# Heads unrolled, late FP4 codes on ScalarE's queue, down products beside the next tile's gate/up

**Trace summary.** How to read it: one execution, slowest core, us unless ns; L and a number is a source line. 1 busy time by engine, 2 the same in 40 slices (tenths; PEclk the granted TensorE clock), 3 DMA queues, 4 the chain that set the end, 5 groups by cost and what they waited for, 6 DMA issues and landing times. The chain is left out here.

```text
span 1443.2 us, 24076 instructions
## 1 busy us (share of the span) xinstructions
PE 1360.7 (94%) x8964; PEld 795.3 (55%) x8964; DVE 980.1 (68%) x2176; ACT 508.1 (35%) x1249; POOL 425.7 (29%) x302
## 2 busy tenths in 40 slices
PE   8999999968999899998999999999998499999997
PEld 6666666435666566665667666654443234343433
DVE  6443443447887688776877777738829796969693
ACT  3222222322333333332343333320001483838281
POOL 0000000003333133331333333320302391929292
PEclk9999999989999999999999999999999699999999
DMA  8555555331001100101010000268550000000000
GB/s 323 218 212 211 212 196 193 118 126 54 31 28 47 61 30 31 59 16 60 31 59 30 18 28 31 89 199 244 166 157 1 0 2 29 0 29 0 29 1 30
DMA packets 59459, 122.53 MB, mean 85 GB/s; under 512 B 4312, under 2 KB 37720, under 8 KB 52696
## 3 DMA queue, kind: packets, MB, share of 16 engines
q1 hardware_dynamic: 59352, 121.07, 24.5%
HBM read 95.89 MB, written 25.17 MB: 84 GB/s over the span
## 5 line engine op out<-in xcount | busy, mean ns | idle before, releaser
L931 POOL TENSOR_TENSOR hd_rotated<-hd_products 64x512 f32<-64x512 f32 x64 | 109.3, 1708 | 725.1 <-DVE hd_products L1116 725.1
L184 PE MATMUL psum<-hd_xt_hi,hqk_hi 128*128 128x512 f16 x512 | 195.8, 382 | 1.7 <-DVE hd_xt_lo L1090 1.7
L185 PE MATMUL psum<-hd_xt_lo,hqk_hi 128*128 128x512 f16 x512 | 195.6, 382 | 0.0
L186 PE MATMUL psum<-hd_xt_hi,hqk_lo 128*128 128x512 f16 x512 | 195.2, 381 | 0.0
L1442 POOL TENSOR_TENSOR ff_part<-ff_part 128x512 f32<-128x512 f32 x88 | 127.7, 1465 | 98.0 <-DVE ff_part L1569 97.6
L184 PE MATMUL psum<-hd_wv_hi,hd_xt_hi 128*128 128x256 f16 x512 | 140.3, 274 | 4.6 <-DVE hd_wv_lo L1095 4.6
L1471 PE MATMUL psum<-ff_xt_hi,gu 128*128 128x512 f16 x352 | 133.9, 380 | 8.2 <-DVE w_rows L1607 3.3
L185 PE MATMUL psum<-hd_wv_lo,hd_xt_hi 128*128 128x256 f16 x512 | 140.3, 274 | 0.0
L186 PE MATMUL psum<-hd_wv_hi,hd_xt_lo 128*128 128x256 f16 x512 | 140.2, 274 | 0.0
L1472 PE MATMUL psum<-ff_xt_lo,gu 128*128 128x512 f16 x352 | 133.4, 379 | 0.0
L1569 DVE SCALAR_TENSOR_TENSOR ff_part<-psum,gu_scale,ff_part 128x512 f32<-128x512 f32 x176 | 119.8, 738 | 6.2 <-ACT ff_part L1519 3.6
(11 more groups left out here) (170 smaller groups left out, 2795.0 us busy)
## 6 DMA issues: line engine op xcount, KB each, us to landing
xa_kv_t<-in_ctx_t_dram SPq DMA_DIRECT2D x16, 1024.0 KB, 5.3
xa_kv<-in_ctx_dram SPq DMA_DIRECT2D x16, 1024.0 KB, 4.8
w_rows<-in_head_weights_dram SPq DMA_DIRECT2D x12, 1024.0 KB, 7.5
z_scratch<-hd_z_hi SPq DMA_DIRECT2D x32, 256.0 KB, 2.2
z_scratch<-hd_z_lo SPq DMA_DIRECT2D x32, 256.0 KB, 2.5
w_rows<-z_scratch SPq DMA_DIRECT2D x8, 1024.0 KB, 8.0
hqk_lo<-z_scratch SPq DMA_DIRECT2D x8, 1024.0 KB, 7.7
xn<-in_x_dram SPq DMA_DIRECT2D x8, 512.0 KB, 3.8
```

What stands on the lines that cost most here:

```text
L184: pe.matmul(out, lh, rh, start=(first and i == 0), stop=False)
L185: pe.matmul(out, lh, rl, start=False, stop=False)
L186: last = pe.matmul(out, ll, rh, start=False, stop=(final and i == k - 1))
L931: pool.tensor_tensor(rotated[0:HALF, w, 0, :], products[0:HALF, w, 0, :], products[0:HALF, w, 2, :], ALU.subtract)
```

**Starting point.**

| | us |
|---|---|
| median of three runs | 1446.46 (1444.58 to 1448.53) |
| profiled execution | 1445.04 |
| its span | 1443.2 |
| TensorE matmul busy | 1360.7 (94%) |
| VectorE busy | 980.1 (68%) |
| ScalarE busy | 508.1 (35%) |
| GpSimd busy | 425.7 (29%) |
| TensorE waiting for issue at L981, the heads' scores | 9.2 in 4 waits, longest 2.9 |
| first matmul of the FFN | at 1138.8 |

**Task.**

```python
x = x + xattn(layernorm(x), ctx, ctx, wq, wk, wv, wo)   # 256 context rows + 64 own rows per sequence
x = x + attn(layernorm(x), W_Q, b_Q, ..., W_O, b_O)      # 16 heads of 128, rope, causal
x = x + ffn(layernorm(x), gate_up_packed, gate_up_scales, down_packed, down_scales)

def ffn(x, ...):                                         # I = 1408, weights are FP4 codes
    w_gu = dequant_fp4(gate_up_packed, gate_up_scales)   # a scale per 128 inputs
    w_down = dequant_fp4(down_packed, down_scales)
    gate_up = einsum('bsh,oh->bso', x, w_gu)
    h = silu(gate_up[..., :I]) * gate_up[..., I:]
    y = einsum('bsi,hi->bsh', h, w_down)
    return y / sqrt(mean(y * y, axis=-1, keepdims=True) + 1e-6)
```

**Patch.** The heads' loop over tiles is written out, and so is the FFN's. In the merge, ScalarE's DMA queue issues the codes of groups 2 and 3, and VectorE also makes the layernorm statistics of tiles 1 and 2 (each tile has its own statistics buffers). In the FFN, 9 of a tile's 44 down jobs (three matmuls each) come right after its gate/up, then the next tile's transposes, then the next tile's 22 gate/up units with the other 35 down jobs spread among them; gate/up groups rotate over five banks and the down results over three. The hidden halves have two buffers. Squares, root chains and stores of a tile move into the next tile's units, and the output is stored in parts of two blocks (2, 1 and 1 for the last tile). The diff, cut:

```diff
-            with eng.Fori(0, NT - 1) as t:
-                tile(t, False)
-            tile(NT - 1, True)
+            for t in range(NT):
+                tile(t, t == NT - 1)
...
-            def load_codes(g):
-                sp.dma_start(codes[g % 2], codes_of(gu_codes, g)).then_inc(gu_loaded[g % 2], 16)
-
...
-            load_codes(1)
+            sp.dma_start(codes[1], codes_of(gu_codes, 1)).then_inc(gu_loaded[1], 16)
...
-                    if half == 0:
-                        sp.wait_ge(gu_decoded, t - 1)
-                        load_codes(t)
...
+            for g in range(2, KD):
+                act.wait_ge(gu_decoded, g - 1)
+                act.dma_start(codes[g % 2], codes_of(gu_codes, g)).then_inc(gu_loaded[g % 2], 16)
...
+                t = b // TT
+                if b % TT == TT - 1 and t < NT - 1:
+                    dve.wait_ge(added, b + 1)
+                    layernorm(dve, t, x2[:, t * TT:(t + 1) * TT, :], xn, stat_of(stat, t), ln_step, xn_ready, by_code=True,
+                              parts=(1, 2, 3) if t == 0 else (1, 2))
...
+        early, late = range(FB - 2), range(FB - 2, FB)
+        jobs = [(i, b) for i in (0, 1) for b in early] + [(i, b) for i in (0, 1) for b in late] + [(i, b) for i in (2, 3) for b in range(FB)]
+
+
+        def jobs_at(t):
+            if t == NT - 1:
+                return jobs, None
+            first = len(early)
+            rest = jobs[first:]
+            starts = [u * len(rest) // UNITS for u in range(UNITS + 1)]
+            return jobs[:first], [rest[n:m] for n, m in zip(starts, starts[1:])]
+
+        def done_after(t, i):
+
+            _, beside = jobs_at(t)
+            return next(u for u in range(UNITS) if (i, FB - 1) in beside[u])
+
+        ROTATE = 5
+        in_order = [("x", 0, k) for k in range(KD)]
+        for t in range(NT):
+            in_order += [("p", t, u, g) for u in range(UNITS) for g in range(KD)]
+            if t < NT - 1:
+                in_order += [("x", t + 1, k) for k in range(KD)]
+        placed = [(unit, n % ROTATE) for n, unit in enumerate(in_order)]
+        placed += [(("y", t, i), ROTATE + (t * TT + i) % (8 - ROTATE)) for t in range(NT) for i in range(TT)]
+        banks = Banks(nc, ctx, "ff", placed, [])
+
...
+            def gate_up(t, u):
+                first = u % 2 * FF + u // 2 * P
+                for g in range(KD):
+                    unit = ("p", t, u, g)
+                    if u == 0:
+                        banks.wait_moved(pe, None, ("x", t, g))
+                    banks.wait_room(pe, None, unit)
+                    pe.matmul(psum_of(unit), gu[:, g, first:first + P], xt_hi[:, g, :], start=True, stop=False)
+                    banks.fills(pe.matmul(psum_of(unit), gu[:, g, first:first + P], xt_lo[:, g, :], start=False, stop=True), None, unit)
+
+            def down(t, i, b):
+                unit = ("y", t, i)
+                h_hi, h_lo = h_pairs[t % 2]
+                if b == 0:
+                    banks.wait_room(pe, None, unit)
+                if i == 0:
+                    pe.wait_ge(h_lo_done, t * FB + b + 1)
+                last = three_passes(pe, psum_of(unit), [(h_hi[:, b, block_of(i)], h_lo[:, b, block_of(i)])],
+                                    [(down_hi[:, b, :], down_lo[:, b, :])], first=(b == 0), final=(b == FB - 1))
+                if b == FB - 1:
+                    banks.fills(last, None, unit)
+
+            turn_xn(0)
+            for u in range(UNITS):
+                gate_up(0, u)
+            for t in range(NT):
+                alone, beside = jobs_at(t)
+                for i, b in alone:
+                    down(t, i, b)
+                if beside is not None:
+                    turn_xn(t + 1)
+                    for u in range(UNITS):
+                        gate_up(t + 1, u)
+                        for i, b in beside[u]:
+                            down(t, i, b)
 
         @block.scalar
         def _(act):
...
+            def square(t, i):
+                if t:
+                    act.wait_ge(squares_done, (t - 1) * TT + i + 1)
+                banks.wait_filled(act, None, ("y", t, i))
+                act.activation(junk[:, i, :], psum_of(("y", t, i)), ACT.Square, accum_out=squares[:, i:i + 1]).then_inc(squares_done, 1)
...
+                    for i in range(TT):
+                        if t and done_after(t - 1, i) in (2 * b - 1, 2 * b):
+                            square(t - 1, i)
...
+            def normalize(t, parts):
+                if 3 in parts:
+                    for k in range(KD):
+                        banks.wait_filled(dve, None, ("x", t - 1, k))
+                layernorm(dve, 0, x2[:, t * TT:(t + 1) * TT, :], xn, stat_of(stat, t), ln_step, xn_ready, by_code=True, parts=parts)
...
+            def finish(t, first, end):
+                at = slice(first, end)
+                dve.wait_ge(squares_done, t * TT + end)
+
+                def done(ins):
+                    ins.then_inc(rms_step, 1)
+                    rms_steps[0] += 1
+                    dve.wait_ge(rms_step, rms_steps[0])
+                done(dve.tensor_scalar(rms["var"][:, at], squares[:, at], 1.0 / D, RMS_EPS, ALU.mult, ALU.add))
+                inverse_root(dve, {k: v[:, at] for k, v in rms.items()}, done)
+                if t:
+                    dve.wait_ge(out_stored[first // 2], 16 * t)
+                for i in range(first, end):
+                    unit = ("y", t, i)
+                    banks.moves(dve.scalar_tensor_tensor(result[:, i, :], psum_of(unit), rms["y"][:, i:i + 1], x2[:, t * TT + i, :],
+                                                         ALU.mult, ALU.add), None, unit)
+
...
+                    for u in (2 * b, 2 * b + 1) if b < FB else ():
+                        scale_and_add(t, u)
+                        if t and u % 2 == 0 and done_after(t - 1, 1) in (u - 3, u - 2):
+                            finish(t - 1, 0, 2)
...
+                    if t == NT - 2 and b in (6, 7):
+                        normalize(t + 1, (b - 5,))
+                    if t < NT - 1 and b == 8:
+                        normalize(t + 1, (3,))
+                if t:
+                    finish(t - 1, 2, 4)
+            for first, end in ((0, 2), (2, 3), (3, 4)):
+                finish(NT - 1, first, end)
...
+        def halves_in(*tensors):
+            return tuple(a[:, 0:FB * TILE].rearrange("p (b t) -> p b t", t=TILE) for a in tensors)
...
+        h_pairs = (halves_in(flat, flat[:, FB * TILE:]), halves_in(*(w[:, :, :].rearrange("p a n -> p (a n)") for w in (wo_hi, wo_lo))))
+        result, junk = (w_rows[:, i, :].rearrange("p (b d) -> p b d", d=D) for i in range(2))
```

More of the change, by code:

```diff
@@ L190, in stat_buffers, with stat_of @@
 def stat_buffers(sb):
[L191 to L193 removed]
+    n = NT * TT
+    return {"six": sb("ln_six", [P, n, 6], F32), "meanvar": sb("ln_meanvar", [P, n, 2], F32),
+            "var": sb("ln_var", [P, n], F32), "half": sb("ln_half", [P, n], I32),
+            "y": sb("ln_y", [P, n], F32), "y2": sb("ln_y2", [P, n], F32)}
+def stat_of(stat, t):
+    return {k: v[:, t * TT:(t + 1) * TT] for k, v in stat.items()}
 HALF_TILE = 2 * P
@@ L1081, in _ @@
             act.wait_ge(zeros_set, 1)
[L1083 removed]
+            for_each_step(step)
         @block.vector
@@ L1404, in ffn_phase, with psum_of @@
         summed, silu_done, hidden_done = sem("summed"), sem("silu_done"), sem("hidden_done")
[L1406 to L1412, removed]
+        early, late = range(FB - 2), range(FB - 2, FB)
[19 more added lines that the diff above has]
+        banks = Banks(nc, ctx, "ff", placed, [])
+        def psum_of(unit):
+            return psum[:, banks.bank(None, unit), :]
         def block_of(i):
@@ L1425, in _, with store @@
         def _(sp):
[L1426 to L1432, removed]
+            def store(t, first, end):
+                for i in range(first, end):
+                    banks.wait_moved(sp, None, ("y", t, i))
+                rows = out_rows[t * TILE + first * P:t * TILE + end * P, :]
+                sp.dma_start(rows.rearrange("(b p) d -> p b d", p=P), result[:, first:end, :]).then_inc(out_stored[first // 2], 16)
+            for t in range(NT):
+                for first, end in ((0, 2), (2, 4)) if t < NT - 1 else ((0, 2), (2, 3), (3, 4)):
+                    store(t, first, end)
+            sp.wait_ge(out_stored[0], 16 * NT)
+            sp.wait_ge(out_stored[1], 16 * (NT + 1))
         @block.gpsimd
         def _(pool):
-            with nc.gpsimd.Fori(0, NT) as t:
+            for t in range(NT):
                 for b in range(FB + 2):
@@ L1439, in _ @@
                         for g in (2, 3):
[L1440 to L1443, removed]
+                            banks.wait_moved(pool, None, ("p", t, u, g))
+                        slot = slot_of(t, u)
+                        pool.tensor_tensor(part[:, slot, 0, :], part[:, slot, 0, :], part[:, slot, 1, :], ALU.add).then_inc(summed, 1)
@@ L1448, in _, with turn_xn @@
```

(108 more changed lines are left out.)

120 lines of the change are left out of this document (23 added, 97 removed).

**Forecast.** TensorE, busy 94% of the span, was taken to bound the kernel almost everywhere. Merge -20, heads -7 and FFN net -6 us made 33 us less: 1413 us expected, between 1396 and 1428.

**Effect.** The kernel needs nearly the same time, 0.39% less.

The changed kernel takes 1440.99 us (median of 7 runs, 1437.89 to 1442.72) against 1445.43 us of the kernel before on the same chips: ratio 0.9961, interval 0.9947 to 0.9974. That is 0.4% faster: some 6 us by the ratio, 4.4 us between the medians. The profiled execution has a span of 1437.2 us against 1443.2.

What follows compares the result with a forecast made beforehand.

Steps and rivals of the forecast that it cites:

- 20 in the merge: Merge: code waits of 30.7 us shrink to about 3, statistics add 11, the clock gives 2; sum -20 us.
- 7 in the heads: Heads: four waits of TensorE for issue, 9.2 us in all, go with the loop, worth -7 us.
- 6 in the FFN: FFN: -18 us from gate/up passes, less what normalization, tile changes and root chains give back; net -6 us.
- The sign: Whole kernel: faster, with a chance of 0.94, against 0.04 for slower.
- VectorE would end 17 to 20 us earlier: End of the merge: VectorE's list ends 17 to 20 us earlier, some 3 us behind TensorE's last product.
- the stretch of three gate/up passes would shrink by 18 us: FFN: three of four gate/up passes gain products beside them and shrink from 44 to 38 us each, -18.
- only 12 would be given back: FFN: 3 us for tile 0's normalization, 1 to 2 at each of three tile changes and each mid-pass root chain.
- put at 3 us: Tile 0's FFN pass: normalization, four blocks of 0.74 us, costs 3 us where VectorE is the limit.
- The fear that five banks would cost TensorE 0.8 us at every unit: FFN, strongest way to slower: 0.8 us at each of 66 units, 53 us, ending at 1460 us; slower had chance 0.04.
- 2 us forecast at the start of the FFN: End of the merge: with a short barrier wait the clock need not fall to 0.50, worth 2 us.

**Why the prediction was wrong.**

Forecast was 1413 us, 33 less: 20 in the merge, 7 in the heads, 6 in the FFN. Measured are 1441 us, some 6 less by the ratio: 1.5 in the merge and 13 ahead of it in the profiled executions, with 8.5 lost in the FFN. The sign was right, by the heads alone; 0.4% is nearer to no change, to which the prediction gave a chance of 0.02, than to the 2.3% of the forecast.

**The main cause.** What made the kernel faster is the heads' loop: with that alone written out the kernel took 1435.26 us against 1446.94 (ratio 0.9918, the whole change 0.9961). The rest of the change took some 6 us of that back. In the merge, TensorE's 24.2 us wait at the barrier was removed and a wait of 21.0 us for z put in its place, by the transfers of FP4 codes on ScalarE's queue that run beside z. In the FFN, TensorE's waits for the other engines grew from 12.2 to 21.9 us: with the old FFN behind the same heads and the same code loads the kernel took 1427.86 us, 13 us less than with the new one, and the FFN 303.4 us instead of 312.9.

**Heads: 7 us forecast, 12.6 measured** (643.3 to 630.7 us from the first transposes to the merge). The mechanism was right and the size was off: the term was taken from the four waits for issue of 9.2 us that TensorE shows at the ends of the loop's iterations, with something deducted, and had nothing for the clock. At each of the two pairs of waits (1.81 and 2.86 us, 2.00 and 2.55 us) the granted clock averaged 0.83 over ten microseconds, and 1.00 there with the loop written out; that is 3.4 us, the rest of the 12.6.

**Merge: 20 us forecast, 1.5 measured.** The step that failed was that VectorE would end 17 to 20 us earlier, "some 3 us behind TensorE's last product"; counted from the start of the merge, VectorE's end and with it the FFN's start came 1.5 us earlier. VectorE's waits for codes did fall from 37 to 7 us and the layernorm statistics moved into the merge did cost 5.5 us a tile (1058.0 to 1063.5 us for tile 1), but TensorE's last product was assumed to stay where it was. It came late, because z of tile 1's second half, issued two microseconds after the codes of group 2, took 30.6 us to land (the median of two transfers; the later one, for which TensorE waited, 41.2) instead of 9.7, and VectorE then waited 18.4 us for TensorE's products. With the codes held back until that z had landed, it took 10.2 us, the wait for z fell to 4.2 us, and the kernel took 1433.53 us. Even then the merge was only 9 us shorter than before the change, as the codes came late and VectorE waited 13.6 us for them: no order of these transfers that was tried gave the 20 us. With the codes in SyncE's queue as before, no wait for z was left and the kernel took 1452.89 us, because VectorE waited 30.5 us for codes again and carried 11 us of statistics more. The traces show the sizes: 11 KB a packet on ScalarE's queue, 1.4 KB on SyncE's, each with about a third of the DMA engines' time, while SyncE's queue moved 1.21 MB in the 14 us in which it moved 4.15 MB alone. Why the engines stood idle for the remaining 30% of the time, and whether SyncE's slow issues (12.4 us for the two transfers of z) were a cause or an effect of the slow landing, stays open. The Trainium skill, "DMA: Bandwidth & Descriptors", section "Queues, rings and completion order", says that a DMA engine takes turns between the queues that have work, a whole packet at a time. The trace agrees in so far as both queues advanced side by side, with nearly equal time, 36.3% and 34.0%; by the profile's count of packets, 888 against 103, they did not take turns one for one, and the order of single packets is not shown by any run here.

**FFN: 6 us gain forecast, 8.5 us loss measured.** The step that failed was that the stretch of three gate/up passes would shrink by 18 us and only 12 would be given back. In the profiled executions, less TensorE's own work at 0.2135 us a matmul of 512 columns (an estimate from the timeline), tile 0 lost 2.6 us more than before, tile 1 nothing, tile 2 3.2 and tile 3 2.5. Three terms of the sum were off.
- The gain was taken as 3 x 6 us, the whole difference between 44 us and 38 us of a gate/up pass. But a pass took 41 to 42 us in the kernel before (1216.9 to 1259.1), as eight banks let TensorE run ahead of VectorE and go on to the down products. A tile of the kernel before takes 74.1 us (1221.1 to 1295.3), of which 308 matmuls at 0.2135 us and 16 transposes at 0.11 us are 67.5; 2.3 us of the rest are waits at its two transitions, and only 4.3 us were to be had in a pass. In tile 1 of the new FFN the 4.3 us shrank to 1.7, but the waits grew from 2.3 to 4.9 us.
- The interruptions were mis-sized. The normalization of the next tile, four blocks in one go on VectorE, was put at 3 us and took 4.48: two blocks of 1.69 and 1.58 us, which ran beside GpSimd's additions, and two of 0.73. Behind it TensorE stopped for 4.57 us, and the granted clock averaged 0.71 over 1169 to 1179 us, 2.9 us of work. Tile 0's pass, with both its transposes and the nine down jobs behind it, took 59.5 us (1124.3 to 1183.9) where TensorE's own work is 203 x 0.2135 + 32 x 0.11 = 46.9. The root chains inside a pass (twelve small dependent steps for the inverse root, and two large ones) took 5.1 us from one scaling of gate/up to the next, against some 3.4 us of TensorE's work that five banks hold with the down products between them; the first two small steps, beside GpSimd, were 0.58 and 1.19 us of it. TensorE stopped 1.25 us at each.
- Tile 3's statistics, which lie in tile 2's pass, were not in the sum at all. TensorE's gaps of 0.9, 1.65 and 2.1 us stand at them and the normalization behind them; that tile takes 77.4 us (1258.0 to 1335.4) where tile 1 takes 74.1.

So the overlap left a full tile at 74.1 us, just what it was before. What confirms the cause: with the root chains left out, the kernel took 1425.54 us, its tile 1 71.0 us instead of 74.1 and its FFN 298.6; with all the work kept, but the chain and the normalization in pieces between the units, it took 1432.37 us and its FFN 306.5 us instead of 312.9. The fear that five banks would cost TensorE 0.8 us at every unit did not come true: without the chains the waits left over 0.5 us were four, at the normalizations and at tile 3's statistics.

**Clock: 2 us forecast at the start of the FFN.** They came: the FFN began at full clock with a barrier wait of 1.0 us. They were given back in tile 0, as above, and at the wait for z: TensorE stood from 996.8 to 1017.8 us, and the granted clock was 0.54 over 1000 to 1010 us, 0.50 over 1010 to 1020 and 0.94 over 1020 to 1030. The Trainium skill, "TensorE: Matmul & The Clock Gate", section "Part 1: The HAM clock gate", says that the clock is set by how busy TensorE has been; these two stretches agree, 0.50 (1.2 GHz) in the long wait for z and a mean of 0.71 between the two levels after the 4.57 us stop.

**What to carry to other kernels.**

When a late load is moved to an idle queue, ask what is in flight beside it: a bulk load that is merely early can delay a smaller-packet load that is due now by 20 us, and a wait on the urgent one gained 7 us here. When work of two stages is laid side by side, count not only whether every engine's sum fits, but the longest stretch in which the engine that frees the banks does something else, against what the banks hold; cut such stretches into pieces between the units. And take the stretch of a pass from the period of a tile less the bottleneck's own work, not from the period of its slowest engine. Where waits stand close together, read the granted clock around them as well: here it cost another 3.4 us beside 9.2 us of waits.

**What the runs showed of the hardware that was not expected.**

- Two queues at once: 11 KB packets on one and 1.4 KB packets on the other left the second 1.21 MB in 14 us, against 4.15 MB with the first idle. SyncE's issue instructions then took 12.4 and 17.1 us for two transfers each, against 1.7 and 6.1 with the codes held back. Together the two queues kept the engines busy 70% of these 14 us, the one alone 96%.
- A hardware loop of three iterations over this body, with its `nop`s and computed addresses, cost 12.6 us in all: 9.2 us of waits at the ends of two iterations, and 3.4 us as the granted clock averaged 0.83 over ten microseconds at each of them. No single wait there was longer than 2.86 us.
- The clock fell after short stops inside the FFN too: 0.71 over the ten microseconds after the stop of 4.57 us, and 0.94 and 0.89 over 1300 to 1320 us of the kernel with spread work, where stops of 3.2 and 2.3 us stand. A stop there costs more than its own length.
- VectorE's small steps took 0.15 to 0.17 us with GpSimd idle. In the three root chains inside a pass the first two took 0.58 and 1.19 us, with an operation of GpSimd beside them, and ended within 0.03 us of its end; one step elsewhere kept its 0.16 us beside GpSimd, so that not every one is slowed. Two of four normalization blocks took 1.69 and 1.58 us beside GpSimd, the other two 0.73. VectorE's scalings of gate/up out of PSUM beside the same operations kept their 0.74 us.
